# Second layer's attention: projection folded into the values, P times V per token tile, score and value products from fp32r halves

**Profile.** The page is one execution under the profiler, slowest core; times in us unless marked ns, Lnnn a source line. Parts: engine busy times, 40 slices in busy tenths (PEclk is TensorE's granted clock), DMA queues, the critical chain, the costliest instruction groups (busy, mean ns, idle before and its releaser), DMA issues.

```text
span 961.0 us, 12529 instructions
## 1 busy us (share of the span) xinstructions
PE 882.2 (92%) x4692; PEld 503.6 (52%) x4692; DVE 642.5 (67%) x1113; ACT 433.5 (45%) x768; POOL 226.0 (24%) x384
## 2 busy tenths in 40 slices
PE   3798899999989898999998898999999999999992
PEld 0357688975444644688876544333333333333341
DVE  6697677762110622475382787999999999999476
ACT  1020323222233034223332223878888888888760
POOL 2822121220100110031021153023333332333411
PEclk9689899999999999999999997999999999999998
DMA  9432400030000000000018870040505234000111
GB/s 329 154 133 89 134 1 1 1 92 1 1 0 1 0 1 1 0 1 1 1 66 179 219 264 1 2 85 20 85 25 89 55 55 82 22 19 21 33 37 52
DMA packets 27835, 56.56 MB, mean 59 GB/s; under 512 B 6970, under 2 KB 14636, under 8 KB 27518
## 3 DMA queue, kind: packets, MB, share of 16 engines
q1 hardware_dynamic: 21056, 43.62, 17.4%
q0 software_dynamic: 6720, 12.15, 4.4%
HBM read 38.48 MB, written 14.91 MB: 56 GB/s over the span
## 4 chain that ended last, share of the span: by engine, by line
PE 83%; DVE 7%; ACT 3%; DMA 3%; issue 2%; POOL 0%; SPq 0%; DVEq 0%; ACTq 0%
PE PA L1273 14%; PE PA L1284 14%; PE PA L1090 9%; PE PD L1112 9%; PE PD L1255 6%; PE PA L1137 6%; PE PA L1026 6%; PE PD L1146 5%; PE PD L1035 3%; PE PA L1018 2%; DVE ST L1468 2%; PE PD L940 1%; PE PD L1026 1%; PE PD L1340 1%; DMA WQ<-in_l_w 1%
## 5 line engine op out<-in xcount | busy, mean ns | idle before, releaser
L1746 DVE TENSOR_REDUCE NMX<-PD 128x2 f32<-128x1024 f32 x256 | 302.2, 1220 | 27.6 <-PE PD L1255 23.2
L922 ACT ACTIVATE R<-PA 128x512 f32<-128x512 f32 x512 | 267.0, 603 | 71.5 <-PE PA L1273 69.8
L1273 PE MATMUL PA<-STKR 50*128 50x512 f32 x512 | 185.2, 454 | 3.6 <-ACT R L922 2.5
L1273 PEld LDWEIGHTS PA<-STKR 50*128 50x128 f32 x512 | 83.1, 188 | 151.6 <-ACT R L922 139.2
L1255 PE MATMUL PD<-STKR 48*128 48x512 f32 x512 | 149.2, 454 | 7.0 <-DVE NMX L1746 4.0
L851 ACT ACTIVATE R<-PA,VEC 128x512 f32<-128x512 f32 x64 | 43.8, 688 | 120.0 <-PE PA L1090 103.5
L1112 PE MATMUL PD<-WHR,HSR 128*128 128x256 f32 x512 | 94.7, 284 | 0.3 <-DVE WLR L1637 0.3
L1090 PE MATMUL PA<-XSR,WHR 128*128 128x512 f32 x256 | 82.2, 403 | 8.8 <-issue 7.2
L1112 PEld LDWEIGHTS PD<-WHR,HSR 128*128 128x128 f32 x512 | 82.1, 191 | 5.3 <-issue 1.5
L1255 PEld LDWEIGHTS PD<-STKR 48*128 48x128 f32 x512 | 61.9, 188 | 31.7 <-DVE NMX L1746 14.1
L1112 PE MATMUL PD<-WLR,HSR 128*128 128x256 f32 x256 | 72.4, 283 | 0.0
(11 more groups left out here) (245 smaller groups left out, 1089.0 us busy)
## 6 DMA issues: line engine op xcount, KB each, us to landing
STKR<-qk_terms SPq DMA_DIRECT2D x32, 384.0 KB, 8.9
R<-in_l_w SPq DMA_DIRECT2D x8, 1024.0 KB, 5.3
W<-in_w SPq DMA_DIRECT2D x4, 1024.0 KB, 10.0
qk_terms<-PARTS SPq DMA_DIRECT2D x8, 512.0 KB, 3.2
qk_terms<-PARTS POOLq DMA_DIRECT2D x8, 512.0 KB, 3.5
R<-in_wcond SPq DMA_DIRECT2D x1, 3584.0 KB, 11.4
S<-row_reciprocals POOLq DMA_DIRECT2D x56, 64.0 KB, 2.1
X<-in_x SPq DMA_DIRECT2D x4, 512.0 KB, 13.6
```

The lines of the kernel that those rows point to most:

```text
L922: act.activation(PB[:, n % 2, j, :], PA[:, e % NEB, :], ACT.Exp).then_inc(s_exp3, 1)
L1273: pe.matmul(PA[:, e % NEB, :], KS[rows, slot(gg), jj, kt * P:(kt + 1) * P], QS[rows, slot(gg), jj, c * HALF:(c + 1) * HALF], start=True, s ...
L1746: ve.tensor_reduce(out, PD[:, o:o + NROW, :], axis=AX_X, op=ALU.max, negate=True).then_inc(s_mred, 1)
```

**Timings so far.**

| what | value |
|---|---|
| time, median of 3 runs | 964.42 us (962.0 to 965.13) |
| the profiled execution: its time, and its span | 962.85 us, 961.0 us |
| TensorE busy (PE) | 882.2 us, 92% of the span |
| VectorE busy (DVE) | 642.5 us, 67% |
| ScalarE busy (ACT) | 433.5 us, 45% |
| share of PE in the chain that ended last | 83% |
| stretch 219.5 to 325.8 us: PE, DVE, ACT busy, granted clock | 101.47, 20.19, 29.85 us of 106.3, clock 0.98 |
| stretch 317.4 to 416.0 us: PE, DVE, ACT busy, granted clock | 90.74, 41.13, 30.71 us of 98.6, clock 0.98 |

**Computes.**

```python
h = film(rmsnorm(x, norm1_w), cond, film1_w, film1_b)
Q = h @ q_w + q_b
K = h @ k_w + k_b
V = h @ v_w + v_b
scores = jnp.einsum('bnd,bmd->bnm', Q, K) * D ** (-0.5)      # one head, D = 256, N = 1024
attn = jax.nn.softmax(scores, axis=-1)
out = jnp.einsum('bnm,bmd->bnd', attn, V)
x = x_in + (out @ proj_w + proj_b)
# then norm2, film2 and an MLP of 1024 hidden columns
```

**Change tried.** The projection is folded into the values: with W' = v_w proj_w and the row v_b proj_w + proj_b, the values are h W', so that the stage pr keeps only its statistics. W' and the row are made once, in two small stages (wt, wv) late in the first layer's MLP. P times V is made per query tile, with the transposed probabilities as the stationary operand and 256 columns of values moving, directly in token layout; VectorE scales it by the reciprocal row sum and adds it to X. Q, K, the values and the transposed probabilities are each kept as a high and a low fp32r part: ScalarE writes the high parts of Q, K and the probabilities, VectorE the low ones and both parts of the values. Scores and P times V are each three fp32r products. The value projection keeps its plain fp32 products, and its banks are taken from PA after the first two score tiles. The order of stages around the attention is changed to match.

```diff
--- before.py
+++ after.py
@@ -105,12 +106,14 @@
 SCHED = [("n0", 0), ("n0", 1), ("tab", 0), ("lr", 0), ("lr", 1), ("bu", 0), ("lr", 2), ("bu", 1), ("lr", 3),
          ("y0", 0), ("yn", 0), ("ws", 0), ("lr", 4), ("lr", 5), ("y0", 1), ("lr", 6), ("lr", 7)]
 assert NLCH == 8 and TWO == P // GCOL
-SCHED += mlps(0, "m", {0: [None, ("ws", 1), ("yn", 1)]}, {NTILE - 1: [("h0", 0)]}) + [("h0", 1), ("lb", 0)]
-SCHED += [("n1", 0), ("qkv", 0), ("att", 0), ("ao", 0), ("n1", 1), ("qkv", 1), ("pr", 0), ("pn", 0), ("att", 1), ("ws", 2), ("ws", 3), ("ao", 1)]
-SCHED += mlps(1, "n2", {0: [None, ("pr", 1), ("pn", 1)], },
+SCHED += mlps(0, "m", {0: [None, ("ws", 1), ("yn", 1)]}, {NTILE - 1: [("h0", 0)], B * NTILE - 6: [("wt", 0)], B * NTILE - 4: [("wv", 0)]}) + [("h0", 1)]
+SCHED += [("n1", 0), ("qk", 0), ("lb", 0), ("att", 0), ("az", 0), ("n1", 1), ("ao", 0), ("qk", 1), ("pr", 0), ("pn", 0),
+          ("att", 1), ("ws", 2), ("az", 1)]
+SECOND = mlps(1, "n2", {0: [None, ("pr", 1), ("pn", 1)]},
               {NTILE: [("x2", 0)], NTILE + 1: [("a1", 0)], NTILE + 2: [("g", 0)], NTILE + 3: [("a2", 0)], NTILE + 4: [("f2", 0)],
                NTILE + 5: [("fn", 0)], NTILE + 7: [("n3", 0), ("qk3", 0), ("qk3", 1)],
                NTILE + 8: [("qk3", 2), ("qk3", 3)]})
+SCHED += SECOND[:1] + [("ws", 3), ("ao", 1)] + SECOND[1:]
 SCHED = [x for x in SCHED if x]
 SCHED += [("x2", 1), ("qk3", 4), ("mx", 0), ("a1", 1), ("qk3", 5), ("mx", 1), ("g", 1), ("qk3", 6), ("mx", 2), ("a2", 1), ("qk3", 7),
@@ -149,6 +152,16 @@
     return [(b, stage, h, k) for h in range(NC) for k in range(KB)]
 
 
+def attention(stage):
+
+    if stage == "att":
+        jobs = [("s", 0), ("s", 1)] + [("v", j) for j in range(TWO)]
+        for t in range(NT - 1):
+            jobs += [("t", t)] + [("s", t + 2)] * (t + 2 < NT) + [("o", t - 2)] * (t >= 2)
+        return jobs
+    return [("o", NT - 3), ("t", NT - 1)] if stage == "az" else [("o", NT - 2), ("o", NT - 1)]
+
+
 def act_jobs(stage, b):
 
...
@@ -231,7 +242,7 @@
 
     seen, out = [0, 0], []
     for _, tag, *_ in jobs:
-        by_dve = int(tag in ("qk3", "v3", "f2"))
+        by_dve = int(tag in ("wt", "wv", "q", "k", "v1", "p", "o", "qk3", "v3", "f2"))
         seen[by_dve] += 1
...
@@ -272,6 +283,11 @@
             PARTS = [at(f"PARTS{u}", o, [P, 2, 2, HALF]) for u, o in enumerate((XN0, WA0))]
             NMT = at("NMT", C20, [UNIT, NPART, P])
             ONES = at("ONES", C20 + NPART * P, [P, 32])
+            VR = at("VR", R0, [P, 2, NT * D])
+            QLR = at("QLR", R0 + 6144, [P, KB * T])
+            QKR = at("QKR", R0 + 8192, [P, 2, KB * T])
+            KLR = at("KLR", R0 + 12288, [P, KB * T])
+            PTR = at("PTR", R0 + 14336, [P, 2, NTURN, T])
         XT = sb("XT", [P, B, KB, T])
         W12 = sb("W12", [P, 2, KB * FF])
@@ -355,13 +371,13 @@
         LBB = T1[0:RANK].rearrange("p (s d) -> p s d", s=2)
         L2W1 = WQF[:, 0:512].rearrange("p (k n) -> p k n", k=KB)
 
-        QT = R[:, 8192:10240].rearrange("p (k t) -> p k t", k=KB)
-        KT = R[:, 10240:12288].rearrange("p (k t) -> p k t", k=KB)
-        V = R[:, 12288:14336].rearrange("p (t d) -> p t d", t=NT)
-        PT = R[:, 16384:20480].rearrange("p (k q) -> p k q", k=NT)
-        OT = [flat(XN[:, b]).rearrange("p (k t) -> p k t", k=KB) for b in range(B)]
-
-        X2T = [OT[1], XT[:, 1]]
+        QT, KT = ([a.rearrange("p (k t) -> p k t", k=KB) for a in (QKR[:, n, :], low[:, :])]
+                  for n, low in enumerate((QLR, KLR)))
+        V = [VR[:, x, :].rearrange("p (t d) -> p t d", t=NT) for x in range(2)]
+        PX = R[:, 4096:6144].rearrange("p (s n) -> p s n", s=2)
+        WVT = C2[:, 0:KB * D].rearrange("p (k n) -> p k n", k=KB)
+        VBC = S2[:, 0:KB * P].rearrange("p (k m) -> p k m", k=KB)
...
@@ -714,8 +734,9 @@
                 return lambda b: rstd(stage, b, eps, rms)
 
             def att(b):
+                po.wait_ge(s_rowbias, 1)
                 for t in range(NT):
-                    po.wait_ge(s_max1, b * NT + t + 1)
+                    po.wait_ge(s_max1, b * NT + t // 2 + 1)
                     prebias(b, t, BC[:, BP, :])
 
...
@@ -851,39 +879,37 @@
                         act.activation(dst, bank(b, tag, c, f_), func, bias=vec(bias, f_)).then_inc(s_aev, 1)
                 return f
 
-            def qkv(b):
+            def qk(b):
                 for name, dst in (("q", QT), ("k", KT)):
                     for c in range(NC):
                         for k in range(KB):
-                            act.activation(dst[:, k, c * HALF:(c + 1) * HALF], bank(b, name, c, k), ACT.Identity,
-                                           bias=vec(name + "_b", k)).then_inc(s_aev, 1)
-
-            def heads_out1(b, c):
-                for k in range(KB):
-                    act.activation(OT[b][:, k, c * HALF:(c + 1) * HALF], bank(b, "o", c, k), ACT.Copy).then_inc(s_aev, 1)
-
-            def att(b):
-                def probs_turn(t):
-
-                    for s in range(2):
-                        act.activation(PT[:, 4 * s:4 * s + 4, (t % TPC) * P:(t % TPC + 1) * P],
-                                       bank(b, "p", t, s).rearrange("p (k q) -> p k q", k=4), ACT.Copy).then_inc(s_aev, 1)
-                    if t % TPC == TPC - 1 and t < NT - 1:
-                        heads_out1(b, t // TPC)
-
-                for t in range(NT):
-                    act.wait_ge(s_nmax, b * NT + t + 1)
-                    act.activation(XT[:, b, t % 2, :], PDF[:, t % 2, :], ACT.Exp, bias=NMS[:, b, t:t + 1],
-                                   scale=float(D) ** -0.5, accum_out=SM[:, b, t:t + 1]).then_inc(s_exp1, 1)
-                    if t >= 1:
-                        probs_turn(t - 1)
-                probs_turn(NT - 1)
+                            act.activation(dst[0][:, k, c * HALF:(c + 1) * HALF], full_bank(b, name, c, k), ACT.Identity,
+                                           bias=vec(name + "_b", k)).then_inc(s_qkh, 1)
+
+            def probs(b, t):
+                act.wait_ge(s_nmax, b * NT + t + 1)
+                act.activation(PX[:, t % 2, :], PDF[:, t % 2, :], ACT.Exp, bias=NMS[:, b, t:t + 1],
+                               scale=float(D) ** -0.5, accum_out=SM[:, b, t:t + 1]).then_inc(s_exp1, 1)
+
+            def probs_turned(b, t):
+                for s in range(2):
+                    act.activation(PTR[:, 0, t % NTURN, s * HALF:(s + 1) * HALF], full_bank(b, "p", t, s), ACT.Copy
+                                   ).then_inc(s_ph, 1)
+
+            def att(stage):
+                def f(b):
+                    for kind, t in attention(stage):
+                        if kind == "s":
+                            probs(b, t)
+                        elif kind == "t":
+                            probs_turned(b, t)
+                return f
 
             def qk3(j):
                 b, tag, side, c, k = qk3_job(j)
...
@@ -1027,22 +1047,6 @@
                                   start=(k == 0), stop=(k == KB - 1))
                 m.then_inc(full, 1)
 
-            def tokens_bank(b, tag, j, lhs, rhs, nk):
-                o = dbank(b, tag, j)
-                for u in range(2):
-                    t = 2 * j + u
-                    for k in range(nk):
-                        m = pe.matmul(o[:, u * D:(u + 1) * D], lhs(k)[:, t * P:(t + 1) * P], rhs(k),
-                                      start=(k == 0), stop=(k == nk - 1))
-                m.then_inc(s_dfull, 1)
-
-            def tokens_out(b, tag, lhs, rhs, nk, ready):
-
-                for j in range(TWO):
-                    if ready:
-                        ready(j)
-                    tokens_bank(b, tag, j, lhs, rhs, nk)
-
             def xt_ready(b, stage, h):
                 evacuated(pe, b, stage, h, KB - 1)
 
@@ -1120,57 +1124,89 @@
                         m.then_inc(s_used, 1)
                 return f
 
-            def qkv(b):
+            def wt(b):
                 pe.wait_ge(s_wain, 32)
+                o = abank(b, "wt", 0)
+                for k in range(KB):
+                    for i in range(KB):
+                        m = pe.transpose(o[:, k * D + i * P:k * D + (i + 1) * P], WA[:, 2, i, k * P:(k + 1) * P], ident[:, :])
+                m.then_inc(s_afull, 1)
+                o = abank(b, "wt", 1)
+                for k in range(KB):
+                    m = pe.transpose(o[:, k * P:(k + 1) * P], BC[:, BV, k * P:(k + 1) * P], ident[:, :])
+                m.then_inc(s_afull, 1)
+
+            def wv(b):
+                evacuated(pe, b, "wt", 1)
+                o = abank(b, "wv", 0)
+                for i in range(KB):
+                    for k in range(KB):
+                        m = pe.matmul(o[:, i * D:(i + 1) * D], WVT[:, k, i * P:(i + 1) * P], WA[:, 3, k, :],
+                                      start=(k == 0), stop=(k == KB - 1))
+                m.then_inc(s_afull, 1)
+                o = abank(b, "wv", 1)
+                for k in range(KB):
```

(214 more changed lines are left out.)

4 lines of the change are left out of this document (2 added, 2 removed).

**Outcome.** New time over old: 0.9604, so faster.

| | before | after |
|---|---|---|
| time, median (range) | 964.77 us (962.0 to 967.23) | 926.81 us (925.08 to 927.46) |
| span of the profiled execution | 961.0 us | 924.4 us |
| TensorE busy, VectorE busy, ScalarE busy | 882.2, 642.5, 433.5 us | 853.0, 683.3, 430.1 us |

The ratio is 0.9604, 95% interval 0.9575 to 0.9634: 38 us faster, where 929 us had been forecast in a range of 920 to 943.

A forecast was written before the change was run, and what follows sets the result against it. TensorE was taken to bound the attention: savings of 11 (scores), 9.5 (P times V) and 17.5 us (projection), less 4 us for the fold, give 34 us, plus a few us of idle time; 929 us predicted, between 920 and 943.

The forecast's parts named there:

- Scores: Second layer's attention: a score tile goes from 3.43 to 2.7 us as four fp32r triples; 16 tiles save 11 us.
- P times V: Attention: eight fp32r triples of 256 columns per query tile, 2.9 us; 46 us against 55.6, saving 9.5 us.
- The projection: Attention: the separate projection, 8.7 us per batch row, goes, saving 17.5 us.
- The waits: Attention: of TensorE's about 12 us idle, a few us come back, against waits for low halves at batch-row heads.
- The forecast's strongest rival: Attention: denser fp32r work lowers the clock for half of 160 us, costing 40 us, about 970 us; slower had chance 0.02.
- The fold: Inside the MLP: about ten transposes and small fp32 products add some 4 us with their waits for evacuation.
- VectorE: Attention: with the added subtractions it needs about 4 us per query tile beside TensorE's 6.6, so stays behind.
- the later stages: After the attention: stages mostly TensorE's in the chain move forward as they are; no size given.

**Why the prediction was right.**

**The main cause.** The attention of the second layer was bound by TensorE, and the change shortens what TensorE does and waits for there by 46 us: the stretch from its first transposes to its last product falls from 201.7 us to 155.7 us. Counted from start to start, waits apart, the projection's 15.5 us are gone, P times V falls from 56.8 to 46.3 us, the scores from 55.3 to 45.2 us, the transposes of the probabilities from 14.8 to 12.8 us, and TensorE's waits from 12.0 to 3.8 us; its other work there changes by 0.3 us. The fold costs some 4.5 us ahead of it, and about 5.7 us are lost behind the MLP that follows; the span falls by 36.6 us and the time by 38 us, to 926.8 us against the 929 us forecast. The change's parts were run apart: with both attention products back in plain fp32, and fold, token layout and order kept, the kernel took 939.5 us, 24.5 us under the kernel before. So about two thirds of the gain belong to fold, layout and order, and a third to the products of halves.

**Scores.** The forecast took three fp32r products of 512 columns at the rate of the MLP, 0.68 us, and so 11 us of saving for 16 score tiles. Measured: a tile behind transposes takes 2.83 us instead of 3.43 us, 9.6 us for 16, and over all 16 tiles the saving is 10.2 us. The term was a little too large: in the MLP the triple took 0.68 to 0.69 us from start to start, and the first products behind the transposes are further apart. With the scores alone put back to fp32 the attention took 165.1 us instead of 155.8 us.

**P times V.** Forecast 9.5 us, from four pieces of 13.9 us, which is a duration; from start to start such a piece takes 13.7 us. At full clock 16 x 2.88 = 46.1 us stand against 54.9 us: 8.8 us. One of the four pieces ran in part at the lower clock and took 15.5 us, so that 10.5 us went out of the trace. With P times V alone back in fp32, in the same layout, a tile took 3.45 us and the stretch 164.2 us. The layout by itself thus costs nothing here: 16 x 3.45 = 55.2 us is what the old layout took.

**The projection.** Forecast 17.5 us, twice the duration of 8.74 us of one row. That row is the second batch row's, behind a standstill of 1.92 us, and took 8.39 us to the next start, at a granted clock of 0.80. The first batch row's projection took 7.07 us at full clock. First its row in the timeline before, then the window of the second:

```profile
317.73 7.07 PE L1035 MATMUL PD<-WA,XN 128*128 128x256 f32 x32
```

```profile
398.79:407.18 8.39, 8.39 (x34) 7.05 (x32) 4.41 (x10) 1.97 (x2) 0.00 (x0) 0.80 0.00 1
```

So 15.5 us went, 2 us less than forecast, and some 1.5 us of them were the lower clock.

**The waits.** The forecast gave "a few us" for them and named no size; its sum of 34 us and its 929 us leave about 1.4 us, and this was the term left furthest too small. TensorE's idle time in the stretch fell from 12.0 to 3.8 us. Before, at the last query tile of each batch row TensorE waited 1.87 us for the exponentials and 0.85 us for the copy of the turned probabilities:

```profile
277.30 1.09 PE L1155 MATMUL PA<-ident,XT 128*128 128x128 f32 x8 [1.87 <-ACT XT L876]
279.25 2.08 PE L1137 MATMUL PA<-R 128*128 128x512 f32 x2 [0.85 <-ACT R L869]
```

This is the timeline before, in the first batch row; after the two waits two instructions take 2.08 us, where at full clock eight of this size take 3.43 us, and the window shows the clock:

```profile
279.20:285.00 5.80, 5.75 (x10) 2.56 (x11) 0.00 (x0) 0.00 (x0) 0.00 (x0) 0.71 0.00 0
```

The half row of P times V that begins there took 15.5 us in place of 13.7. So here a wait of 2.7 us cost another 1.8 us by the clock. In the second batch row the same two waits were followed by full clock:

```profile
379.65 14.00 PE L1137 MATMUL PA<-R 128*128 128x512 f32 x32 [0.85 <-ACT R L869]
```

```profile
379.65:393.49 13.84, 13.84 (x33) 6.14 (x34) 4.49 (x2) 4.14 (x3) 0.00 (x0) 1.00 0.01 1
```

In the new order products of an older tile stand in these places. With that lag taken out, waits came back (1.62 us at tile 6 of both batch rows, 1.82 us at the end), the stretch grew by 5.4 us and the time to 930.2 us. So some 5 of the 8 us belong to the lag; the rest was not taken apart. The granted clock over the whole new stretch is 1.00, against 0.98 before. The Trainium skill's page "TensorE: Matmul & The Clock Gate", in "What's actually happening", states that the slow clock is the default and that "activity releases the throttle"; the two figures agree with it. The forecast's strongest rival, that denser fp32r work would lower the clock, went the wrong way. Its price was also low: at the lower level four instructions took 3.78 us in place of 1.98 us behind the MLP, so 80 us of work would cost some 70 us more by these rows (an estimate), and not 40.

**The fold.** Forecast 4 us. Its products take 3.0 us on TensorE in the open, and with the fold left out the attention began 5 us earlier in the trace than in the kernel after: 3 to 5 us by the traces. The kernel without it took 919.7 us, 6.5 us less by the ratios.

**VectorE.** The forecast had it behind TensorE, and so it was: 94 us busy in 156 us. TensorE waits for it at the head of the batch rows, 1.66 and 1.56 us for the low half of K; with the scores back in fp32 it still waited 0.87 and 0.78 us there for ScalarE, so the low halves cost about 0.8 us each. Two more waits for a low half are of 0.19 us.

**What was missed.** The forecast had the later stages move forward as they are. They did not: the piece between the second MLP and the attention of the last layer grew from 57.2 to 62.9 us. There TensorE waits for a transfer, 4.19 us where it had been 2.98 us, and afterwards ran at a granted clock of 0.71 over 68 instructions whose busy time grew from 10.2 to 14.7 us. With four idle products put into the wait, the first instructions behind it ran at full speed again (1.98 in place of 3.78 us), the piece took 59.5 us, and the kernel 921.9 us; the mean granted clock of the whole execution was 0.969 to 0.971 in its four executions, and 0.965 or 0.966 in the four of the kernel after. So standing still lowered the clock there.

How much it lowers it does not follow from the length of the wait. The same 68 instructions, behind a wait of 4.16 us in the kernel without the lag, and behind one of 3.06 us in the kernel without the fold:

```profile
486.70:500.60 13.90, 11.82 (x68) 4.57 (x68) 5.00 (x5) 4.21 (x8) 0.00 (x0) 0.88 1.02 235
```

```profile
476.90:493.80 16.90, 14.96 (x68) 5.32 (x68) 4.99 (x5) 4.21 (x8) 0.00 (x0) 0.70 0.86 200
```

So 11.8 us of busy time follow the longer wait and 15.0 us the shorter one, where 10.2 us followed the 2.98 us of the kernel before. Why is open. It also varies between executions of one kernel: in the four of the kernel without the lag the mean granted clock was 0.964 to 0.970, so one trace gives this loss only roughly. The later landing goes with a later issue: the queue issues the load 4.27 us ahead of the MLP's last transposes (471.06 against 475.33 us), where before it was 5.85 us (510.62 against 516.47 us):

```profile
510.62 2.54 SPq L594 DMA_DIRECT2D STKR<-qk_terms  x4
```

```profile
471.06 1.76 SPq L614 DMA_DIRECT2D STKR<-qk_terms  x4
```

The load comes after stores of the same data, whose last one is issued 9.35 us ahead of the transposes in both kernels; why more time passes between them in the kernel after is open.

So the nearness of the totals is in part luck. The forecast allowed about 39 us for the attention, and it was 46: the waits, the clock and the shorter transposes were left too small, the projection and the scores taken too large. The 5.7 us lost behind the MLP, which the forecast did not have, took most of that surplus back.

**What to carry to other kernels.**

Price a product from start to start in a stretch at full clock, and look at the granted clock of a row, and at the other rows of the same line, before taking its duration as what a removal saves. Where TensorE bounds an attention, put products of an older tile wherever it would wait for the evacuation of a new one: two waits of together 2.7 us cost 4.5 us in one batch row here, by the clock that fell behind them, and 2.7 us in the other. Expect a gain to shift the waits of later, untouched stages, and read those stages in the trace as well.

**What the runs showed of the hardware.**

- At full clock, three fp32r products of 512 columns took 0.68 to 0.71 us and one plain fp32 product 0.86 us; with 256 columns 0.36 us and 0.43 us. The split into halves thus saves a sixth to a fifth of TensorE's time with 512 columns and a sixth with 256, if the halves cost nothing elsewhere.
- The granted clock fell after waits of 2.7 us in two parts in one batch row and stayed full after the same waits in the other. Behind the MLP it fell after single waits of 2.49, 2.81, 2.87, 3.06, 4.16 and 4.19 us in six kernels and stayed full after one of 2.98 us in the kernel before. It stayed full after waits of 1.66 us at the head of a batch row.
- How long it stayed low did not follow the wait: 68 instructions that take 10.2 us of busy time at full clock took 11.8 us after 4.16 us of standstill, 14.7 us after 4.19 us and 15.0 us after 3.06 us.
- Work that computes nothing (3.6 us of it) in the longer wait kept the clock full for the instructions behind it.
